# Token-type masks moved behind the row maxima of layer 0, and the products for the shares moved behind the first gate product

## The edit

In TensorE's list the two products of `setup_shares(0)` go from between the scores of the two tiles to behind `l0_gate_x(0)`. In VectorE's list `setup_experts` goes behind both `l0_max`, and the copies of `setup_shares(0)` go behind both `l0_normalise`. No instruction is added or taken away.

```diff
@@ TensorE's list
             l0_memory(0)
             l0_memory(1)
             l0_scores(0)
-            setup_shares(0)
             l0_scores(1)
             l0_gate_x(0)
+            setup_shares(0)
             l0_probs(0)
             l0_probs(1)
             l0_read(0)
@@ VectorE's list
             setup_const()
+            l0_max(0)
+            l0_max(1)
             setup_experts()
-            l0_max(0)
-            setup_shares(0)
-            l0_max(1)
             l0_normalise(0)
             l0_normalise(1)
+            setup_shares(0)
             setup_media()
             setup_pos()
             l0_fused(0)
```

## What the kernel has to compute

```python
# layer 0
memory_proj = einsum('bme,de->bmd', memory, W_mem)
scores = einsum('bnd,bmd->bnm', x, memory_proj) / sqrt(D)
attn = softmax(scores, axis=-1)
memory_context = einsum('bnm,bmd->bnd', attn, memory_proj)
gate = sigmoid(einsum('bnf,df->bnd', concatenate([x, memory_context], -1), W_gate) + b_gate)
x = rmsnorm(x + gate * memory_context, norm_w)
# layer 1: the mask is true where a token and the next one both have type 1
vm[:, :-1] = (tt[:, :-1] == 1) & (tt[:, 1:] == 1)
mixed = where(vm, rmsnorm(x) @ v_qkv, rmsnorm(x) @ l_qkv)
...
# layers 2 and 3: cross-attention and a feed-forward block with residuals
```

## The kernel as it stood

| | |
|---|---|
| time, median of 3 runs | 186.52 us (185.33 to 186.81) |
| time of the profiled execution | 186.62 us |
| span of its slowest core (core 5) | 184.7 us |
| spans of the 8 cores | 184.6, 178.6, 183.8, 179.4, 179.4, 184.7, 179.2, 182.5 us |
| mean granted TensorE clock of the 8 cores | 0.953, 0.990, 0.972, 0.980, 0.981, 0.953, 0.981, 0.972 |
| TensorE (PE) busy, core 5 | 163.1 us, 88% |
| VectorE (DVE) busy | 119.3 us, 65% |
| ScalarE (ACT) busy | 120.1 us, 65% |
| GpSimd (POOL) busy | 85.7 us, 46% |

### Profiler output for the unedited kernel

The page is one execution under the profiler, slowest core; times in us unless marked ns, Lnnn a source line. Parts: engine busy times, 40 slices in busy tenths (PEclk is TensorE's granted clock), DMA queues, the critical chain, the costliest instruction groups (busy, mean ns, idle before and its releaser), DMA issues.

```text
span 184.7 us, 4584 instructions; the slowest of 8 cores (178.6 to 184.7 us)
## 1 busy us (share of the span) xinstructions
PE 163.1 (88%) x1770; PEld 127.8 (69%) x1770; DVE 119.3 (65%) x272; ACT 120.1 (65%) x359; POOL 85.7 (46%) x89
## 2 busy tenths in 40 slices
PE   2699997999975865998999999999999998989794
PEld 2557696776452443786695688978968986878693
DVE  0460317999888932996659687766477696757641
ACT  2321348679776978887942278999696759664440
POOL 8920116861676399959892218814613301112100
PEclk9965589999999997899999999999999999999999
DMA  5899999999041090000038500000000000000001
GB/s 99 241 330 303 360 318 349 325 355 325 27 149 78 0 340 6 2 4 0 4 89 254 231 0 4 4 2 4 0 0 4 4 0 0 4 4 0 4 0 57
DMA packets 4280, 19.73 MB, mean 107 GB/s; under 512 B 610, under 2 KB 1700, under 8 KB 2724
## 3 DMA queue, kind: packets, MB, share of 16 engines
q1 hardware_dynamic: 4260, 19.46, 32.3%
HBM read 19.19 MB, written 0.26 MB: 105 GB/s over the span
## 4 chain that ended last, share of the span: by engine, by line
PE 58%; DVE 11%; POOL 10%; ACT 9%; issue 7%; DMA 2%; SPq 1%; POOLq 0%
PE bank_A L384 13%; PE bank_B L384 13%; PE bank_D L384 11%; PE bank_C L384 9%; ACT e L970 5%; POOL wA L1667 5%; POOL wB L1667 3%; DVE e L1377 2%; DMA tok<-in_tokens 2%; PE bank_A L678 2%; POOL stats L1634 1%; SPq L350 1%; PE bank_B L678 1%; PE bank_C L678 1%; PE bank_D L521 1%
## 5 line engine op out<-in xcount | busy, mean ns | idle before, releaser
L1667 POOL TENSOR_TENSOR wA<-wA 128x512 f16<-128x512 f32 x33 | 40.1, 1223 | 23.1 <-ACT wA L885 17.4
L1667 POOL TENSOR_TENSOR wB<-wB 128x512 f16<-128x512 f32 x16 | 19.2, 1206 | 14.9 <-ACT wB L885 14.9
L1634 POOL TENSOR_TENSOR stats<-stats,neghalf 128x1 f32<-128x1 f32 x16 | 9.5, 592 | 23.8 <-DVE stats L1251 23.1
L1377 DVE TENSOR_TENSOR e<-e,mx 128x512 f32<-128x512 f32 x16 | 13.7, 859 | 0.6
L1445 DVE CAST wA<-wA 128x512 f16<-128x512 f32 x17 | 9.6, 588 | 4.2 <-POOL wA L1667 4.2
L1639 POOL TENSOR_SCALAR stats<-stats 128x1 f32<-128x1 f32 x8 | 2.1, 257 | 18.8 <-ACT pT L902 18.6
L885 ACT ACTIVATE wB<-wB 128x512 f16<-128x512 f32 x16 | 9.8, 637 | 0.6 <-POOL wB L1667 0.5
L885 ACT ACTIVATE wA<-wA 128x512 f16<-128x512 f32 x16 | 10.0, 631 | 0.3 <-POOL wA L1667 0.2
L384 PE MATMUL bank_C<-wA,at 128*128 128x256 f16 x72 | 8.5, 272 | 0.2 <-DVE at L1488 0.2
L1449 DVE TENSOR_SCALAR pT<-x,stats 128x256 f32<-128x256 f32 x8 | 5.0, 620 | 5.6 <-POOL stats L1634 5.6
L1494 DVE TENSOR_TENSOR at<-e,at 128x512 f16<-128x512 f32 x8 | 5.5, 690 | 4.2 <-ACT at L1076 4.2
(11 more groups left out here) (324 smaller groups left out, 481.4 us busy)
## 6 DMA issues: line engine op xcount, KB each, us to landing
wB<-in_w SPq DMA_DIRECT2D x5, 1024.0 KB, 29.8
wA<-in_w SPq DMA_DIRECT2D x4, 1024.0 KB, 11.5
wA<-in_w SPq DMA_DIRECT2D x2, 1536.0 KB, 10.4
wA<-in_w SPq DMA_DIRECT2D x1, 1792.0 KB, 24.9
wA<-in_w SPq DMA_DIRECT2D x2, 512.0 KB, 9.0
wA<-in_w SPq DMA_DIRECT2D x1, 768.0 KB, 20.2
w<-in_w_gate SPq DMA_DIRECT2D x1, 512.0 KB, 5.8
wB<-in_w SPq DMA_DIRECT2D x1, 512.0 KB, 3.9
```

The lines of the kernel that those rows point to most:

```text
L1377: nc.vector.tensor_tensor(heads(e[c][g][:]), heads(e[c][g][:]), mx[c][g][:, 0, :].unsqueeze(2).broadcast_to([P, NH // NC, S]), ALU.mult).t ...
L1634: nc.gpsimd.tensor_tensor(stats[g][:, 9:10], stats[g][:, 8:9], neghalf[:], ALU.pow).then_inc(sems["r"], 1)
L1667: nc.gpsimd.tensor_tensor(lo, loaded_chunk(n, i), hi, ALU.subtract).then_inc(s_split[n], 1)
```

## On the chip

New time over old: 0.9865, so faster.

The changed kernel took 183.73 us (median of 4 runs), against 186.11 us for the kernel before on the same chip. The ratio is 0.9865, with a 95% interval of 0.9816 to 0.9913: 1.35% faster. The profiled execution took 183.85 us.

A forecast was written before the change was run, and what follows sets the result against it. The prediction took TensorE to bound the kernel (88% busy on the slowest core). Its sum was 186.52 - 5.3 = 181.2 us, the front's 0.5 us counted as lost again, with a range of 179.0 to 185.3 us.

The forecast's parts named there:

- The cause of the gain: TensorE on core 5, nearly idle in 8.0 to 9.4 us, then granted clock 0.54; earlier scores of tile 1 should avoid this.
- the model core: Core 3, said to have its masks sooner, worked 1.06 us of 8.0 to 9.4 us and ended 5.3 us before core 5.
- The front's own gain of 0.5 us: Before the gate product: scores of tile 1 no longer wait for masks, worth some 0.5 us, counted as lost again.
- Every core should look like core 3: With the scores moved up, all cores run like core 3 (179.4 against 184.7 us on core 5), worth 5.3 us.
- Weight loads as the place where time is given back: At the front, weight loads filling the DMA engines were to take back the 0.5 us gained there.
- The doubt about core 1: Core 1 kept clock 0.990 despite the same gap; if one core's clock falls anyway, time stays near 186.3 us.
- The bound: Over the whole kernel, TensorE was taken as the bound, 88% busy on the slowest core.

## Looking back

### Why the prediction was right in its direction and half off in its size

The prediction said 181.2 us with a range of 179.0 to 185.3 us, a gain of 5.3 us. Measured were 183.73 us against 186.11, a gain of 2.4 us. The main cause of the gain is TensorE's clock; most of what is missing from the forecast was lost again to a wait for late weights of layer 3 while layer 1 was at work.

**The cause of the gain: right.** The prediction put the gain on TensorE's clock. Before, TensorE stood still before 9.4 us on cores 0, 2, 5 and 7 and had about half the clock (0.51 to 0.54 in 10.2 to 13.5 us, 1.2 GHz being 0.50) afterwards, to 24 us on cores 0 and 5. After, no core falls there; the granted clock is 1.00 in 10.2 to 20 us on all eight, and the four products of tile 0's gate with x took 1.13 us on each of them, where cores 0 and 5 needed 2.08 us before. The main cause is shown by adding 13 matmuls, whose result nobody reads, into the gap of the old kernel with nothing reordered: 184.64 us, ratio 0.9879, against 183.73 us and 0.9865 for the change.

**How the model core was read: wrong.** The prediction took core 3 as the model because its masks came sooner. They didn't: its last mask operation ran from 7.88 to 9.32 us, as on core 5. What differed was the scores of tile 0, which came late on core 3 (8.38 us, on core 5 7.10 us), so TensorE stood still for 0.34 us there instead of 1.62:

```profile
7.88 1.44 DVE L1281 TENSOR_SCALAR of_l<-of_v 1x256 f16<-1x256 f16 x1
...
8.38 0.66 PE L384 MATMUL bank_C<-k,xT 128*128 128x128 f32 x4
9.38 0.20 PE L384 MATMUL bank_D<-one,of_v 1*128 1x1 f16 x2 [0.34 <-DVE of_l L1281]
```

The step from no gap to no fall of the clock held all the same on all eight cores of the changed kernel.

**Why TensorE stood still.** The masks were slow most likely because of GpSimd, which the prediction didn't see. Before, GpSimd was clearing a buffer in two operations, the first until about 7.4 us, the second until 9.25 on core 5. On six cores the first mask operation began between 5.95 and 6.98 us and ended at 7.50 or 7.51 on every one, and the last one ran from 7.88 to 9.32 us; on core 2 the first one took 3.24 us, from 6.46 us. After, on core 3, the same operations take 0.27 and 0.22 us once the clearing is done:

```profile
10.41 0.27 DVE L1275 TENSOR_SCALAR of_l<-tok 1x256 f16<-1x256 int32 x1
...
11.06 0.22 DVE L1281 TENSOR_SCALAR of_l<-of_v 1x256 f16<-1x256 f16 x1
```

The Trainium skill, page "SBUF — State Buffer", section "Who interferes with whom", says that VectorE in its two-port modes and GpSimd lock a shared port against each other for a whole instruction. The trace agrees in its times; no run here moved the clearing, so this link is argued and not shown.

**The front's own gain of 0.5 us, counted as lost again: about right on the slowest core, open for the rest.** The cores that kept their clock before put out layer 0 for tile 1 at 23.42 or 23.43 us; after, the eight do so between 22.47 and 24.10 us, and the core that ended last at 23.54. With such idle products in the gap and the late conversions moved, the old order took 183.31 us, and the new order with the same move 181.72 us. But the idle products delay late cores by themselves, so this difference doesn't give the worth of the order.

**"Every core should look like core 3", which had ended at 179.4 us: the step that failed.** It held up to 56 us, within 0.5 us. The slowest core's output of layer 0 moved from 29.59 to 23.54 us, 6.05 us earlier and level with core 3 before (23.43). But core 3 was fast in the middle while its neighbour was late. With all cores in step, both members of a pair of neighbours ask for their 1.5 MB of layer 3's weights within 1 us. Core 3 gets them 9.3 us after its issue instead of 7.2, ScalarE waits 1.4 us for them ahead of work that layer 1 needs, and the middle (from the output of layer 0 to the first rows of layer 2) of the slowest core takes 68.51 us instead of the 66.17 that core 3 needed before: 2.3 us. That is the difference between the slowest span forecast (179.4) and measured (182.0), to 0.3 us; some 0.4 us of it were lost before 51 us, the rest at the wait. The wait is shown as the cause by moving ScalarE's two conversions of these weights from ahead of these copies to a later place in its list: it takes the changed kernel to 181.72 us, ratio 0.9718, with 66.14 us in the middle and the slowest core at 179.8 us. Loading only half of the weights gives 182.07 us. It wasn't the clock: on the four late cores the products behind the wait ran at full speed (48 in 2.84 us), with TensorE standing still for 0.74 to 1.03 us before them. That the neighbour makes the weights late is argued: of the thirteen waits for this load in the profiles, twelve were on the core of its pair that issued later, and in the thirteenth the two issued within 0.01 us. The same move on the kernel before gives 0.9963 (0.9910 to 1.0016): that wait counts only once the clock no longer sets the slowest core.

**Weight loads as the place where time is given back: right in kind only.** The prediction set 0.5 us for loads at the front. The loss came from one load near 60 us, on one core of each pair, and was 2.3 us on the slowest.

**The doubt about core 1: justified.** The prediction named core 1, which kept its clock in spite of the same gap. Standing still isn't the only thing that decides. Before, it stood still for 1.49 us there and stayed at 1.00, and core 5 fell after 1.62 us. With the masks first on VectorE but TensorE in the new order, one core of eight had its products at half pace from 7.9 to about 19.7 us, and the time was 184.74 us (ratio 0.9858). What decides on a single core stays open.

**The bound.** TensorE's share of 88% is the same before and after and said nothing: it counted the half clock as work.

### What to carry to other kernels

- A short standstill of TensorE near the start can cost several times its own length through the clock (here 1.62 us of standing still and 6.2 us between the outputs of layer 0 of cores 5 and 3). Compare the granted clock of all cores in the stretch behind it; if cores differ, something to do in the gap, even useless products, is a cheap test. Such products can also outlast the gap, so they don't measure what a new order is worth.
- A core that is fast in the old profile isn't the model for all cores in the new one. Where cores were staggered by accident, putting them in step can make neighbours load at the same time; look for conversions of late weights that stand ahead of needed work in an in-order list.
- Two costs in a row on different cores hide each other: a repair that measures nothing today may be worth 1.5% after the next one.

### What was not expected of the hardware

- The record of the granted clock can say 1.00 while products run at half pace. The same four products took 1.16 us on one core with the masks first on VectorE and 1.17 us on one with the old order and the late conversions moved, against 0.66 on others. At the start the same holds, as core 1 before shows in two equal pairs of products:

```profile
4.93 1.06 PE L384 MATMUL bank_A<-w,cT 128*128 128x256 f32 x2
...
6.64 0.70 PE L384 MATMUL bank_A<-w,cT 128*128 128x256 f32 x2
```

  The Trainium skill, page "TensorE: Matmul & The Clock Gate", section "What's actually happening", says that "the default state is throttled, and activity releases the throttle"; the 1.06 us against 0.70 agree. The length of a product is the surer sign.
- Of two neighbouring cores that issued this load 0.4 to 0.8 us apart, the later one's data began to flow about 2 us after its issue, the earlier one's after 0.8 to 0.9 us (57.24 to 58.0 and 58.06 to 60.25 us on cores 0 and 1 after). Cores 4 and 5, which issued together, both began after some 0.9 us, and their loads landed after 9.2 and 7.4 us.
- A VectorE operation on one partition that takes 0.2 to 0.3 us took 1.44 and 3.24 us while GpSimd cleared buffers.
